# Routing tables and first expert weights made inside the first stage's last batch, shared rows loaded during the routed stage, and five gather slots instead of three

### Which function is being tuned?

```python
xn = layernorm(x)                                   # x: (4, 1024, 256)
q, k, u = relu(xn @ Wq) / 4, relu(xn @ Wk) / 4, silu(xn @ Wu)
kv = einsum('bhlk,bhlv->bhkv', k, xn @ Wv)          # per batch of 1024 tokens and head
s = (srms_norm(einsum('bhlk,bhkv->bhlv', q, kv)) * u) @ Wo
shared = (silu(xn @ Sg) * (xn @ Su)) @ Sd * sigmoid(xn @ sgate)   # hidden size 704
w, ids = top_k(softmax(xn @ gate_w.T), 4)
routed = sum(w[e] * ((silu(xn @ G[e]) * (xn @ U[e])) @ D[e]) for e in ids)   # hidden size 176
out = x + s * silu(shared + routed)
```

### Which lines change?

In the first stage the tile tables are made by VectorE right after the last batch's ranks, ahead of the shared hidden rows, and so are the last exponents and routing weights. The raw weights of experts 0 and 1 are loaded during the last batch and split by ScalarE and VectorE, and the first three tiles of rows are loaded into the ring before the stage ends; the ring is the first stage's buffer of normalised rows, which the last batch no longer uses, as it is normalised in place. In the routed stage the sync engine's loop is cut into pieces of five tiles, and after each of the first ten pieces one load of 512 KB brings half of a half batch's shared rows into buffers of their own (five half batches of seven). The last stage loads the other two half batches into the experts' weight buffers, has five gather slots, and orders the last steps of a tile on ScalarE and VectorE behind the next hidden rows.

```diff
+EARLY = 2 * NB - 3
+EVERY = 5
...
         ident = sb("ident", [P, P], F32, top)
+        stage = sb("stage", [P, 2 * UB, H], F32, top)
         w_raw = sb("w_raw", [P, 2, NW], F32, top)
...
+        landed = sem("landed", top)
...
+        xl = [sb(f"xl_{k}", [P, EARLY, KC, TS], R32, top) for k in ("hi", "lo")]
+        xl_in = [sem(f"xl_in{v}", top) for v in range(2 * NB - 1)]
...
         xin = sb("xin", [P, UB, S, H], F32, ctx)
-        xn0 = sb("xn", [P, TB, H], F32, ctx)
         xn1 = w_raw[:, :, :].rearrange("p e n -> p (e n)")[:, 0:TB * H].rearrange("p (t h) -> p t h", t=TB)
-        xn = (xn0, xn1)
+        xn = (stage, xn1, stage, xin[:, :, :, :].rearrange("p u s h -> p (u s) h"))
+        ring = stage[:, :, :].rearrange("p (r s) h -> p r s h", s=S)
         xs_hi = sb("xs_hi", [P, KC, UB * T], R32, ctx)
...
         rp = sb("rp", [P, TB, 24], F32, ctx)
-        sg = sb("a_sg", [P, 2, TS], F32, ctx)
-        h = sb("a_h", [P, 2, TS], F32, ctx)
+        sgh = sb("a_sgh", [P, 4, TS], F32, ctx)
+        sg, h = sgh[:, 0:2], sgh[:, 2:4]
         h_hi = sb("a_h_hi", [P, 2, TS], R32, ctx)
...
-        w0_raw = q_sb[:, :, :].rearrange("p k n -> p (k n)")[:, 0:NW]
         zero = sb("zero", [P, S, H], F32, ctx)
...
                "firstf": sb("firstf", [P, E + 1], F32, ctx), "step": sb("step", [P, E], F32, ctx),
-               "cmp": xin[:, :, :, :].rearrange("p u s h -> p (u s h)")[:, 0:NTILE * E].rearrange("p (g e) -> p g e", e=E),
+               "cmp": sgh[:, :, :].rearrange("p r n -> p (r n)")[:, 0:NTILE * E].rearrange("p (g e) -> p g e", e=E),
                "row": sb("row", [P, NTILE], F32, ctx), "cap": CAP}
...
+        we_in = [sem(f"a_we_in{i}", ctx) for i in range(2)]
         x_in = [sem(f"a_x_in{i}", ctx) for i in range(UB)]
...
+        tables = sem("a_tables", ctx)
         xn_ready = sem("a_xn_ready", ctx)
...
                     next_x(1)
+                    if b == NB - 1:
+                        sp.wait_ge(rows_free, 2)
+                        for e in range(2):
+                            sp.dma_start(w_raw[:, e], wffn[e]).then_inc(we_in[e], 16)
                     spill(0)
...
                     sp.dma_start(xg[bass.ds(e * CAP + n_e, T), :].rearrange("(s p) h -> p s h", p=P), zero[:, :, :]).then_inc(tails, 16)
-                sp.wait_ge(o_ps, NB * PAIRS)
-                sp.dma_start(w0_raw, wffn[0]).then_inc(w0_in, 16)
                 sp.wait_ge(tails, 16 * E)
+                sp.wait_ge(tables, 1)
+                sp.wait_ge(dealt, NB * DEAL)
+                for g in range(PRELOAD):
+                    load_tile(sp, xg, route, ring, g, CAP).then_inc(landed, 16)
+                    sp.wait_ge(landed, 16 * (g + 1))
                 sp.wait_ge(cleared, 16 * CLEAR)
...
                                 xg, bass.IndirectOffsetOnAxis(ap=row_b[:, b % 2, t, k:k + 1].bitcast(mybir.dt.uint32), axis=0),
-                                xn[b % 2][:, t, :], None).then_inc(dealt, 16)
+                                xn[b][:, t, :], None).then_inc(dealt, 16)
                     pool.wait_ge(dealt, (b + 1) * DEAL)
...
                         head_out(i + 3)
-                    if b < NB - 1:
-                        exponents(b)
...
+                    exponents(b)
...
+                for e in range(2):
+                    act.wait_ge(we_in[e], 16)
+                    nc.scalar.copy(w_hi[:, e], w_raw[:, e]).then_inc(we_high, 1)
+                act.preload_act_table(ACT.Silu)
+                act.wait_ge(tables, 1)
                 for j in range(4):
...
                 head_out(LAST + 3)
-                exponents(NB - 1)
-                act.wait_ge(w0_in, 16)
-                nc.scalar.copy(w_hi[:, 0], w0_raw).then_inc(w0_high, 1)
...
                     b, u = n // UB, n % UB
-                    if b >= 2 and u == 0:
-                        dve.wait_ge(rows_free, b - 1)
+                    if b == 2 and u == 0:
+                        dve.wait_ge(rows_free, 1)
                     if b == 1 and u == 0:
...
                     for t in range(u * S, (u + 1) * S):
-                        last = nc.vector.tensor_scalar(xn[b % 2][:, t, :], xin[:, u, t % S, :], mv[:, t, 0:1],
+                        last = nc.vector.tensor_scalar(xn[b][:, t, :], xin[:, u, t % S, :], mv[:, t, 0:1],
                                                        rn[:, NSQ + t:NSQ + t + 1], ALU.subtract, ALU.mult)
...
+                def split_expert(e):
+                    dve.wait_ge(we_high, e + 1)
+                    nc.vector.memset(f32(w_lo[HALF:P, e, CD + H:NW]), 0.0)
+                    split_low(nc.vector, w_raw[:, e], w_hi[:, e], w_lo[:, e])
...
                         normalise(n + UB + 1)
-                    keep_heads(b)
...
+                        keep_heads(b)
...
+                link(nc.vector.tensor_tensor(route["count"][:, :], before[:, :], ebase[:, :], ALU.subtract))
+                link(tile_tables(nc, link, start, ebase, route, tmp))
+                dve.sem_inc(tables, 1)
+                keep_heads(NB - 1)
+                routing_weights(NB - 1)
+                split_expert(0)
                 hidden(0)
...
                 low(5)
-                link(nc.vector.tensor_tensor(route["count"][:, :], before[:, :], ebase[:, :], ALU.subtract))
-                link(tile_tables(nc, link, start, ebase, route, tmp))
-                routing_weights(NB - 1)
+                split_expert(1)
                 link(chosen_rows(nc, link, route, moved, there))
-                nc.vector.memset(f32(w_lo[HALF:P, 0, CD + H:NW]), 0.0)
-                dve.wait_ge(w0_high, 1)
-                split_low(nc.vector, w0_raw, w_hi[:, 0], w_lo[:, 0]).then_inc(w0_ready, 1)
...
                             last = nc.tensor.transpose(psX[:, k * T + s * P:k * T + (s + 1) * P],
-                                                       xn[n // UB % 2][:, n % UB * S + s, k * P:(k + 1) * P], ident[:, :])
+                                                       xn[n // UB][:, n % UB * S + s, k * P:(k + 1) * P], ident[:, :])
                     last.then_inc(xT_ps, 1)
...
+RING = 4
+PRELOAD = 3
...
+def load_tile(sp, xg, route, ring, g, CAP):
...
+    row = sp.value_load(route["tile_row"][0:1, bass.ds(g, 1)], min_val=0, max_val=E * CAP - T)
+    return sp.dma_start(ring[:, g], xg[bass.ds(row, T), :].rearrange("(s p) h -> p s h", p=P))
...
     with ExitStack() as ctx:
-        RING = 4
         LAG = 2
-        ring = sb("ring", [P, RING, S, H], F32, ctx)
+        ring = stage[:, :, :].rearrange("p (r s) h -> p r s h", s=S)
         rows = sb("rows", [P, S, H], F32, ctx)
...
         w_ready = sem("e_w_ready", ctx)
-        landed = sem("e_landed", ctx)
         copied = sem("e_copied", ctx)
...
                 sp.sem_inc(stored, 32)
-                def load(g, slot):
-                    row = sp.value_load(route["tile_row"][0:1, bass.ds(g, 1)], min_val=0, max_val=E * CAP - T)
-                    sp.dma_start(ring[:, slot], xg[bass.ds(row, T), :].rearrange("(s p) h -> p s h", p=P)).then_inc(landed, 16)
...
-                for g in range(RING):
-                    load(g, g)
+                for g in range(PRELOAD, RING):
+                    load_tile(sp, xg, route, ring, g, CAP).then_inc(landed, 16)
                     sp.wait_ge(landed, 16 * (g + 1))
...
                 tiles = sp.value_load(route["first"][0:1, E:E + 1], min_val=E, max_val=NTILE - 4)
-                with sp.Fori(0, tiles - LAG) as g:
+                for i in range(2 * EARLY):
+                    with sp.Fori(i * EVERY, (i + 1) * EVERY) as g:
+                        refill(g + LAG)
+                        store(g)
+                    sp.dma_start(f32(xl[i % 2][:, i // 2]), xsd[i // 2, i % 2]).then_inc(xl_in[i // 2], 16)
+                with sp.Fori(2 * EARLY * EVERY, tiles - LAG) as g:
                     refill(g + LAG)
...
-                pool.sem_inc(w_ready, 1)
...
-                nc.gpsimd.memset(f32(w_lo[HALF:P, 1, CD + H:NW]), 0.0).then_inc(zeroed, 1)
-                pool.wait_ge(zeroed, 1)
-                pool.wait_ge(landed, 16)
-                for i in (1, 2):
+                pool.sem_inc(w_ready, 2)
...
+                for i in (2, 3):
                     pool.dma_start(w_raw[:, i % 2], wffn[i]).then_inc(w_in[i % 2], 16)
...
                     split()
-                    pool.wait_ge(w_split, i)
+                    pool.wait_ge(w_split, i - 1)
                     if not isinstance(i, int):
...
                     pool.sem_inc(passed["pool"], 1)
-                    split_next(i, p, i_in, lambda: split_weights(nc, pool, w_raw[:, p], w_hi[:, q], w_lo[:, q], wh_done, i, w_split))
+                    split_next(i, p, i_in, lambda: split_weights(nc, pool, w_raw[:, p], w_hi[:, q], w_lo[:, q], wh_done, i - 1, w_split))
                     pool.sem_inc(w_ready, 1)
...
-                split_next(1, 1, 16, lambda: split_weights(nc, pool, w_raw[:, 1], w_hi[:, 1], w_lo[:, 1], wh_done, 1, w_split))
```

(80 more changed lines are left out.)

### What does the profiler show before the change?

The page is one execution under the profiler, slowest core; times in us unless marked ns, Lnnn a source line. Parts: engine busy times, 40 slices in busy tenths (PEclk is TensorE's granted clock), DMA queues, the critical chain, the costliest instruction groups (busy, mean ns, idle before and its releaser), DMA issues. The chain is left out here.

```text
span 749.5 us, 17360 instructions
## 1 busy us (share of the span) xinstructions
PE 652.8 (87%) x4516; PEld 602.5 (80%) x4517; DVE 497.4 (66%) x1296; ACT 344.6 (46%) x771; POOL 377.6 (50%) x464
## 2 busy tenths in 40 slices
PE   4899889899992689999999999999779999999950
PEld 3888778789881689999999999999668888888840
DVE  6658649375378467777777777677525767776775
ACT  3344353363343355565556555555423434343431
POOL 1957676775660332434333333333077666666661
PEclk9899999999997699999999999999979999999985
DMA  7538347264630545555555445544363667453443
GB/s 274 180 124 283 120 159 248 98 218 153 224 130 0 168 137 184 165 170 168 163 172 178 152 166 182 176 138 140 114 232 98 216 207 231 135 147 106 148 129 96
DMA packets 83912, 122.31 MB, mean 163 GB/s; under 512 B 8864, under 2 KB 67232, under 8 KB 83744
## 3 DMA queue, kind: packets, MB, share of 16 engines
q1 hardware_dynamic: 69424, 78.42, 32.0%
q0 software_dynamic: 14448, 43.40, 18.2%
HBM read 66.48 MB, written 55.31 MB: 162 GB/s over the span
## 5 line engine op out<-in xcount | busy, mean ns | idle before, releaser
L1523 POOL DMA_INDIRECT ye<-yg,row x128 | 127.3, 995 | 96.3 <-issue 36.8
L1167 POOL CAST w_hi<-w_raw 128x256 fp32r<-128x256 f32 x75 | 33.4, 487 | 151.2 <-PE e_psD L1065 147.4
L359 POOL DMA_INDIRECT xg<-w_raw,row_b x64 | 64.0, 999 | 29.4 <-issue 22.2
L359 POOL DMA_INDIRECT xg<-xn,row_b x64 | 63.7, 996 | 28.4 <-issue 18.9
L1077 ACT CAST e_hm_s<-e_hm 64x256 fp32r<-64x256 f32 x71 | 28.8, 406 | 96.9 <-PE e_psD L1065 96.9
L1172 POOL TENSOR_TENSOR w_lo<-w_raw,w_hi 128x256 fp32r<-128x256 f32 (+1 forms) x75 | 60.6, 838 | 1.2
L1391 PE MATMUL e_psX<-ident,rows 128*128 128x128 f32 x288 | 44.2, 277 | 17.7 <-DVE rows L1374 16.7
L1091 DVE TENSOR_TENSOR e_hm<-e_psM,e_sgm 64x256 f32<-64x256 f32 x71 | 30.2, 426 | 41.5 <-ACT e_sgm L1072 40.9
L1360 DVE TENSOR_TENSOR x_lo<-e_psX,x_hi 128x512 f32 (+1 forms) x72 | 49.8, 692 | 7.8 <-ACT x_hi L1315 5.1
L1096 DVE TENSOR_TENSOR e_hm_s<-e_hm,e_hm_s 64x256 fp32r<-64x256 f32 x71 | 32.6, 459 | 28.9 <-ACT e_hm_s L1077 28.2
L1579 DVE TENSOR_TENSOR h<-s_psU,sg 128x512 f32<-128x512 f32 x35 | 24.1, 689 | 41.3 <-PE s_psU L1662 27.1
(11 more groups left out here) (251 smaller groups left out, 2288.7 us busy)
## 6 DMA issues: line engine op xcount, KB each, us to landing
ring<-xg SPq DMA_DIRECT2D x75, 256.0 KB, 2.7
yg<-y SPq DMA_DIRECT2D x71, 256.0 KB, 2.2
w_raw<-wffn POOLq DMA_DIRECT2D x15, 640.0 KB, 4.4
xin<-x SPq DMA_DIRECT2D x16, 256.0 KB, 3.9
yg<-zero SPq DMA_DIRECT2D x16, 256.0 KB, 4.8
xg<-zero SPq DMA_DIRECT2D x16, 256.0 KB, 2.2
w_raw<-x SPq DMA_DIRECT2D x16, 256.0 KB, 4.8
out<-w_raw SPq DMA_DIRECT2D x16, 256.0 KB, 2.7
```

The costliest lines, as they stand in the source:

```text
L359: nc.gpsimd.indirect_dma_start(xg, bass.IndirectOffsetOnAxis(ap=row_b[:, b % 2, t, k:k + 1].bitcast(mybir.dt.uint32), axis=0), xn[b % 2][: ...
L1167: last = nc.gpsimd.tensor_copy(w_hi[:, c:c + H], raw[:, c:c + H])
L1523: nc.gpsimd.indirect_dma_start(ye[:, m % YRING, s, k, :], None, yg, bass.IndirectOffsetOnAxis(ap=row4[:, tile_of(m) + s, k:k + 1].bitcast( ...
```

### What were the times without the change?

| what | us |
|---|---|
| median of 3 executions | 748.56 (747.88 to 750.37) |
| the profiled execution's own time | 751.14 |
| its span | 749.5 |
| TensorE busy in the span | 652.8 (87%) |
| VectorE busy | 497.4 (66%) |
| GpSimd busy | 377.6 (50%) |
| ScalarE busy | 344.6 (46%) |
| from 230 to 250 us: TensorE busy, of 20 us | 1.53 |
| from 250 to 540 us: TensorE busy, of 290 us | 278.36 |
| from 710 to 749 us: TensorE busy, of 39 us | 12.52 |

### What was expected?

TensorE was taken not to limit the hand-over (VectorE's tail, barrier, first row load) or the last stage (GpSimd's gathers). Sum: 748.6 - 10 - 26 + 1, about 713 us, range 705 to 726.

### What happened to the run time?

Run time went down by 3.6%.

| | us |
|---|---|
| before, median of 4 executions | 749.46 (747.88 to 753.46) |
| after, median of 4 executions | 722.56 (720.49 to 726.08) |
| ratio after to before, 95% interval | 0.9638 (0.9582 to 0.9694) |
| profiled execution after, and its span | 720.49, 718.8 |

The kernel is 26.9 us faster. The two profiles differ by more, 749.5 - 718.8 = 30.7 us of span. A table by segments shows where; its marks are TensorE's last key-value product of the last batch, the first expert's product, the first gather of the last stage, TensorE's last product, and the end.

A forecast was written before the change was run, and what follows sets the result against it.

The forecast's parts named there:

- the two places: Hand-over to the routed stage, about 10 us gained, and last stage, about 26 us; TensorE is not the limit at either.
- The hand-over, about 10 us: Between first and routed stage: TensorE's 19.6 us gap falls to about 5, less about 4 us delay; about 10 us gained.
- The routed stage, 1 us lost to ten loads of 512 KB: Routed stage: ten loads of 512 KB among the routed tiles' own transfers; 1 us allowed as cost.
- the 43 us: Routed stage: loads hold up row loads and stores, 0.6 us for each of 71 tiles, about 755 us; slower 0.03.
- The last stage ends by the gathers, and TensorE needs about 20 us for two tiles: Last stage: GpSimd's 128 gathers, 127.3 us, decide its end; TensorE and gathers each need about 20 us for two tiles.
- Five slots, 26 us: Last stage: five slots instead of three hide GpSimd's 27.2 us of waiting for VectorE; about 26 us gained.
- Shared rows already there: Start of the last stage: TensorE is spared 8.6 us, but the gathers decide, so nothing is counted.

### Why was the prediction right in its direction and 10 us too low?

The main cause of the result: the change closed the idle time between the first and the routed stage (12.5 us: 10.0 until the first expert's product, 2.5 in the routed stage), and took 14.6 us out of the last stage. The hand-over by itself, with the last stage as before, measured 12.6 us faster than the kernel before (738.48 against 751.06 us). In the last stage TensorE and VectorE set the pace, and not the gathers. The forecast of 713 us (its terms add up to 713.6) had 10 and 26 us for the two places; 722.56 us were measured.

- *The hand-over, about 10 us: right.* The forecast took TensorE's gap of 19.6 us down to 5 and paid 4 us for the work that moves ahead of the shared hidden rows. The trace has 4.7 us for the gap and 4.9 us for the delay, net 10.0 us; over the seven profiles with this code the net is 8.5 to 10.6 us. The delay came by another way than by the work's own time alone: TensorE waited 2.99 us for a silu, and then ran some 3 us at half its clock, which cost another 1.6 us.
- *The routed stage, 1 us lost to ten loads of 512 KB: too high, and a gain was left out.* In the five profiles with these loads the stage took 291.9 to 292.9 us, in the two without them 291.8 and 292.2 us, so they cost nothing that stands clear of this spread, and nothing of the 43 us came that the forecast named as the way to a slower kernel. Before the change the stage took 294.4 us. In a stretch near its start TensorE was busy 17.55 of 20 us, and after it 19.99 of 20: three loads of rows are now made before the stage starts, so the first store of results leaves 11.4 us after the first expert's product instead of 18.2, and TensorE no longer waits behind it. This is read off the traces, as no run changes these loads alone. The forecast counted nothing for it.
- *The last stage ends by the gathers, and TensorE needs about 20 us for two tiles: this step failed.* In the chain of waits of the kernel before, 14 of a half batch's 17 groups of products add up to 20 us, which is the figure of the forecast; while the chain went on over VectorE and ScalarE, TensorE was working all the same. Its busy time in one half batch of 24.8 us was 23.95 us in the trace of before. With a third of VectorE's adds of gathered rows left out, TensorE was busy 129.64 of 130 us, at 23.55 us per half batch; with a third of TensorE's gate and up products left out, VectorE's stream, with its waits for ScalarE, held a half batch at 23.82 us. The gathers need 21.2 us. So GpSimd's 27.2 us of waiting were slack of an engine that was ahead, all but the last landing.
- *Five slots, 26 us: mis-sized for that reason.* With the slots put back to three in the whole change the last stage was 2.8 us longer (727.40 us in all), and TensorE's last product came no later, though GpSimd waited for VectorE again. Added to the hand-over alone they took 2.1 us off the last stage (733.59 us in all).
- *Shared rows already there: counted as nothing, worth 5.2 us in the last stage.* Where the products set the pace, starting them 4.7 us sooner (first product 4.0 us after the first gather before, 0.7 us ahead of it after) moves the end by about as much. The forecast had TensorE spared 8.6 us, which is its wait for these rows before; 4.0 us of it stayed, at the change of stages.
- *The orders of ScalarE and VectorE: not in the sum, worth 5.8 us in the last stage.* With the old orders in the whole change the kernel took 728.85 us: 24.8 us for a half batch instead of 24.1, and 5.4 us for a tile in the tail instead of 4.6 to 4.8.

The range of 705 to 726 us held, since three parts that weren't counted (2.5, 5.2 and 5.8 us) made up for much of the one that was counted at 26 us and gave 2 to 3. That the sum came so near is no credit to the argument on the last stage.

What was left open: how the 2.99 us of TensorE's wait for the silu divide between the tables, the exponents and the two casts ahead of it, which no run takes apart.

The Trainium skill, "Perfetto Trace Analysis", section "Identifying the Most-Contended Engine", says that the busy share of matmuls is a poor measure of TensorE's headroom, and goes by the achieved flops and the busy share of the weight loads instead. By the weight loads TensorE would seem to have room here: with a third of VectorE's adds of gathered rows left out, they were busy 113.45 of 130 us, 87%. The measurement decides otherwise: matmuls were busy 129.64 us of the same 130, and a half batch took just the 23.5 us of the matmuls.

### What carries over to other kernels?

When a producer waits for a free slot, look at what its consumer waits for before pricing the wait: if the consumer is paced by another engine, more slots only move the waiting, and are worth no more than the last landing behind the last product. Take an engine's need for one step from its busy time in a window of exactly one step, not from its pieces in a chain of waits, which leaves out the work that the engine does beside the chain. Where two engines sit within some 1% of each other (23.5 and 23.8 us here), relieving one gains little (0.3 and 0.6 us of a half batch of 24.1 us here); it pays to relieve both or to look at the stage's start and tail. And price a wait of TensorE with what follows it: here a wait of 2.99 us cost another 1.6 us by the clock.

### What did the runs show of the hardware?

The first stage's time up to its last key-value product differed by up to 6.6 us between profiles with the same code there (183.1 to 189.7 us), by TensorE's clock. The time at a granted clock of 0.50 in it adds up to nothing where it took 183.1 and 183.5 us, to some 3 us where it took 183.9 and 184.4 us, and to some 14 us where it took 189.0 to 189.7 us. The windows of the whole change, and of the kernel that differs from it only in the number of gather slots of the last stage:

```profile
90.00:92.00 2.00, 0.64 (x5) 0.43 (x5) 1.51 (x4) 0.59 (x1) 1.40 (x2) 1.00 0.20 72
92.00:94.00 2.00, 2.00 (x10) 1.74 (x11) 0.00 (x0) 0.00 (x0) 1.69 (x2) 1.00 0.60 205
94.00:96.00 2.00, 1.27 (x8) 0.96 (x7) 0.00 (x0) 1.07 (x2) 1.39 (x3) 1.00 0.33 123
```

```profile
90.00:92.00 2.00, 0.51 (x5) 0.42 (x4) 1.32 (x4) 0.59 (x1) 1.65 (x2) 1.00 0.40 143
92.00:94.00 2.00, 1.32 (x5) 1.00 (x4) 0.35 (x2) 0.59 (x1) 1.39 (x3) 0.70 0.56 161
94.00:96.00 2.00, 2.00 (x7) 1.56 (x6) 0.00 (x0) 0.00 (x0) 1.70 (x2) 0.50 0.45 167
```

Both have a short stretch with little work at 90 us (busy 0.64 and 0.51 of 2 us). In the first the granted clock stays at 1.00 (2.4 GHz), in the second it falls to 0.50 (1.2 GHz) between 92 and 96 us, and in this second profile such drops stand near 20, 125 and 145 us too. The Trainium skill, "TensorE: Matmul & The Clock Gate", section "Part 1: The HAM clock gate (the "warmup" mystery)", says that the number of slow matmuls at a kernel's start varies from run to run of the same kernel. These two traces show such a variation later on, in the middle of a stage. So spans of two single profiles can differ by some us that no line of the diff has made, and segments have to be compared beside the medians.
